# First-norm factors kept on chip in place of stored rows, and new engine orders, in a transformer block

**Trace summary.** The page is one execution under the profiler, slowest core; times in us unless marked ns, Lnnn a source line. Parts: engine busy times, 40 slices in busy tenths (PEclk is TensorE's granted clock), DMA queues, the critical chain, the costliest instruction groups (busy, mean ns, idle before and its releaser), DMA issues. The chain is left out here.

```text
span 2765.3 us, 46841 instructions
## 1 busy us (share of the span) xinstructions
PE 2571.4 (93%) x14174; PEld 1303.0 (47%) x14175; DVE 1779.8 (64%) x3810; ACT 1454.6 (53%) x2959; POOL 735.9 (27%) x1327
## 2 busy tenths in 40 slices
PE   8997999999999999999997887999884899999996
PEld 5664233333333333333332553444363677777775
DVE  5664888888888888888882776777455222222221
ACT  2343277777777777777776555777520122222221
POOL 5443000000000000000002664666454333333332
PEclk9999699999999999999999998999986999999998
DMA  6878643344444434444413778999673112112123
GB/s 188 247 219 243 83 65 58 54 63 66 68 68 68 64 55 58 62 68 68 68 21 92 227 215 160 169 167 171 145 221 116 29 30 32 32 31 34 30 33 79
DMA packets 488483, 274.33 MB, mean 99 GB/s; under 512 B 303168, under 2 KB 456784, under 8 KB 488112
## 3 DMA queue, kind: packets, MB, share of 16 engines
q1 hardware_dynamic: 466080, 238.36, 42.4%
q0 software_dynamic: 16192, 30.16, 5.8%
q10 hardware_dynamic: 6032, 3.62, 0.6%
HBM read 172.15 MB, written 103.31 MB: 100 GB/s over the span
## 5 line engine op out<-in xcount | busy, mean ns | idle before, releaser
L947 DVE TENSOR_REDUCE att_cross_neg_max<-att_cross_ps_s 128x1 f32<-128x401 f32 x2048 | 1027.8, 567 | 154.1 <-PE att_cross_ps_s L866 151.8
L1041 ACT ACTIVATE att_cross_probs<-att_cross_ps_st 128x512 f32<-128x512 f32 (+1 forms) x1664 | 879.8, 601 | 293.4 <-PE att_cross_ps_st L885 280.3
L866 PE MATMUL att_cross_ps_s<-att_cross_k_pack,att_cross_q_pack 96*128 96x401 bf16 x2048 | 656.5, 343 | 10.6 <-DVEq L933 10.2
L885 PE MATMUL att_cross_ps_st<-att_cross_q_pack,att_cross_k_pack 99*128 99x512 bf16 (+1 forms) x1664 | 630.9, 382 | 10.2 <-ACT att_cross_probs L1041 4.7
L900 PE MATMUL att_cross_ps_o<-att_cross_probs,att_cross_v_tiles 128*32 128x512 f32 (+1 forms) x3328 | 443.0, 605 | 0.1
L866 PEld LDWEIGHTS att_cross_ps_s<-att_cross_k_pack,att_cross_q_pack 96*128 96x128 bf16 x2048 | 201.3, 98 | 371.1 <-DVE att_cross_neg_max L947 242.2
L989 POOL CAST att_cross_neg_max_parts<-att_cross_neg_max_merged 128x16 bf16<-128x16 f32 x32 | 6.3, 196 | 1139.9 <-DVE att_cross_neg_max_merged L940 1139.9
L885 PEld LDWEIGHTS att_cross_ps_st<-att_cross_q_pack,att_cross_k_pack 99*128 99x128 bf16 (+1 forms) x1664 | 163.9, 99 | 308.0 <-ACT att_cross_probs L1041 191.7
L947 DVE TENSOR_REDUCE att_self_neg_max<-att_self_ps_s 128x1 f32<-128x128 f32 (+3 forms) x512 | 216.8, 484 | 84.2 <-PE att_self_ps_s L869 84.0
L2114 DVE COPY moe_hiddenT<-moe_ps_h 128x256 f32<-128x256 f32 x142 | 60.2, 424 | 296.9 <-PE moe_ps_h L2017 296.9
L1041 ACT ACTIVATE att_self_probs<-att_self_ps_st 128x256 f32<-128x256 f32 (+3 forms) x512 | 199.2, 437 | 74.4 <-PE att_self_ps_st L885 63.1
(11 more groups left out here) (220 smaller groups left out, 2882.8 us busy)
## 6 DMA issues: line engine op xcount, KB each, us to landing
att_cross_k_pack<-k_parts SPq DMA_DIRECT2D x32, 600.4 KB, 7.0
k_parts<-in_part SPq DMA_DIRECT2D x72, 256.0 KB, 4.0
att_cross_k_pack<-k_parts SPq DMA_DIRECT2D x32, 400.2 KB, 9.1
in_rows<-in_ctx_dram SPq DMA_DIRECT2D x24, 512.0 KB, 4.9
v_rows<-in_v_biased SPq DMA_DIRECT2D x24, 512.0 KB, 3.8
att_cross_v_tiles<-v_rows SPq DMA_DIRECT2D x128, 96.0 KB
out_rows<-att_cross_out_buf SPq DMA_DIRECT2D x32, 256.0 KB, 10.4
out_rows<-att_self_out_buf SPq DMA_DIRECT2D x32, 256.0 KB, 4.3
```

Of the source, the lines that this page charges most:

```text
L866: mm = nc.tensor.matmul(ps_s[bank][:, 0:w], qp[v.buf][0:SROWS, j, q * P:(q + 1) * P], kp[v.buf][0:SROWS, j, s:s + w], start=True, stop=not ...
L885: mm = nc.tensor.matmul(ps_st[bank_of_step[s]][0:rows, q0:SEQ], kp[u.buf][0:MROWS, j, t * P:t * P + rows], qp[u.buf][0:MROWS, j, q0:SEQ], ...
L947: nc.vector.tensor_reduce(nmax[v.odd][:, j * QT + q, i:i + 1], ps_s[bank][:, 0:w], AX.X, ALU.max, negate=True).then_inc(s_read, 1)
L1041: nc.scalar.activation(pr[0:rows, (u.odd * STEPS + s) % RING, q0:SEQ], ps_st[bank_of_step[s]][0:rows, q0:SEQ], ACT.Exp).then_inc(exp_done, 1)
```

**Old kernel.**

| | us |
|---|---|
| median of three runs (2763.69 to 2770.27) | 2764.47 |
| the profiled execution's own time | 2767.01 |
| its span in the profile | 2765.3 |
| TensorE busy over the span | 2571.4 |
| VectorE busy | 1779.8 |
| ScalarE busy | 1454.6 |
| GpSimd busy | 735.9 |

**Reference program.**

```python
x1 = x + xattn(layernorm(x), ctx, ctx, Wq, bq, Wk, bk, Wv, bv, Wo, bo)
h0 = layernorm(x1)                    # (x1 - mean) / sqrt(var + 1e-5)
# _L0_ffn_ref(h0, ...)
r  = h0 * rsqrt(mean(h0 * h0) + 1e-6) * g1
q, k, v = r @ wq, r @ wk, r @ wv      # q and k rotated by position
h  = h0 + causal_attention(q, k, v) @ wo
y  = h + moe(rmsnorm(h, g2), w_router, wg, wu, wd)   # top 2 of 8 experts
out = x1 + y
```

**Change tried.**

`project_self` no longer forms or stores `h0`. It keeps the factors of the first norm (1/std and -mean/std, eight columns a batch) in `first_norm`, and `finish_self` forms `h0` from the loaded `x1` with four activations a batch on ScalarE. The second scale, which came from the mean square of the normed rows (a square root of ScalarE, two products, a second square root, a product), now comes straight from the variance: 1/sqrt((1 + 1e-6) var + 1e-5 * 1e-6), beside 1/sqrt(var + 1e-5), so that both roots, both reciprocals and both products with the mean are made at once. SyncE, VectorE, ScalarE and GpSimd take their parts in new orders, and for k the middle and low bf16 parts are made one turn later. TensorE's order stays. Shortened at the "..." marks.

```diff
             def _(dve):
                 nc.vector.memset(keep["ln_eps"][:, :], LN_EPS)
                 nc.vector.memset(keep["rms_eps"][:, :], RMS_EPS)
+                nc.vector.memset(keep["both_eps"][:, :], RMS_EPS * LN_EPS)
                 dve.wait_ge(ident_in, 16)
                 nc.vector.tensor_copy(keep["ident_b"][:, :], keep["ident"][:, :])
                 for k, n in enumerate(order):
...
         on = p.sb("o_normed", [P, KC, SEQ])
         xb = p.sb("x_biased", [P, QT, DIM])
         x1 = p.sb("x1", [P, QT, DIM])
-        h0 = p.sb("h0", [P, QT, DIM])
         xr = p.sb("x_rms", [P, QT, DIM])
         norm = Norms(p)
-        scale = p.sb("norm_scale", [P, QT])
-        minus_mean = [p.sb(f"norm_minus_mean{i}", [P, QT]) for i in range(2)]
+        root = p.sb("norm_roots", [P, 2, QT])
+        factors = p.sb("norm_factors", [P, 2, 2, QT])
+        scale, minus_mean = factors[:, 0, :, :], factors[:, 1, :, :]
         xT = p.sb("xT", [P, KC, SEQ])
         t1 = [p.sb(f"rope_cos{w}", [P, KC, SEQ]) for w in range(2)]
         t2 = [p.sb(f"rope_sin{w}", [P, KC, SEQ]) for w in range(2)]
...
                     sp.dma_start(x1_rows[bass.ds(b * SEQ, SEQ), :].rearrange("(t p) d -> p t d", p=P), x1[:, :, :])\
                       .then_inc(x1_sent, 16)
 
-                def store_h0(b):
-                    sp.wait_ge(h0_ready, b + 2)
-                    sp.dma_start(h0_rows[bass.ds(b * SEQ, SEQ), :].rearrange("(t p) d -> p t d", p=P), h0[:, :, :])\
-                      .then_inc(h0_sent, 16)
-
                 def store_parts(w, b):
                     sp.wait_ge(low_ready[w], b + 2)
                     for a in range(3):
...
                     sp.wait_ge(sent[1], SENT * (batches - 2))
                     packs.load_kq(sp, Unit(0, b))
 
-                turns(sp, batches, ((5, store_k), (4, store_v), (3, store_h0), (4, store_q), (2, store_x1), (0, load)),
+                turns(sp, batches, ((2, store_x1), (5, store_k), (4, store_q), (3, store_v), (0, load)),
                       ((2, load_packs, 0),),
                       {2: lambda: first.send_late(sp), 3: lambda: sp.wait_ge(first.late_inv_sent, 16)})
                 sp.wait_ge(sent[0], SENT * (batches + 1))
                 packs.last_count = SENT * (batches + 1)
                 sp.wait_ge(v_sent, 16 * (batches + 1))
                 sp.wait_ge(x1_sent, 16 * (batches + 1))
-                sp.wait_ge(h0_sent, 16 * (batches + 1))
 
             @block.tensor
             def _(pe):
...
                     dve.wait_ge(xb_ready, b + 2)
                     dve.wait_ge(x1_sent, (b + 1) * 16)
                     dve.wait_ge(xr_ready, b + 1)
-                    dve.wait_ge(h0_ready, b + 1)
                     nc.vector.tensor_tensor(x1[:, :, :], ps_o[:, :, :], xb[:, :, :], ALU.add).then_inc(x1_ready, 1)
                     dve.drain()
                     norm.moments(nc, dve, x1).then_inc(mv_ready, 1)
 
-                def minus(out, factor):
-                    return nc.vector.scalar_tensor_tensor(out=out[:, :], in0=norm.mv[:, :, 0], scalar=-1.0,
-                                                          in1=factor[:, :], op0=ALU.mult, op1=ALU.mult)
-
-                def mean_square(b):
-                    dve.wait_ge(std_ready, b + 1)
-                    nc.vector.reciprocal(norm.rstd[:, :], norm.std[:, :])
+                def scales(b):
+                    dve.wait_ge(roots_ready, b + 1)
+                    dve.wait_ge(kept, b + 1)
+                    nc.vector.reciprocal(scale[:, :, :], root[:, :, :])
                     dve.drain()
-                    nc.vector.tensor_tensor(norm.square[:, :], norm.rstd[:, :], norm.rstd[:, :], ALU.mult)
-                    minus(minus_mean[0], norm.rstd)
-                    dve.drain()
-                    nc.vector.tensor_tensor(norm.ms[:, :], norm.square[:, :], norm.mv[:, :, 1], ALU.mult)\
-                      .then_inc(ms_ready, 1)
-
-                def both_scales(b):
-                    dve.wait_ge(rms_ready, b + 1)
-                    nc.vector.reciprocal(norm.rrms[:, :], norm.rms[:, :])
-                    dve.drain()
-                    nc.vector.tensor_tensor(scale[:, :], norm.rstd[:, :], norm.rrms[:, :], ALU.mult)
-                    dve.drain()
-                    minus(minus_mean[1], scale).then_inc(scale_ready, 1)
+                    nc.vector.scalar_tensor_tensor(out=minus_mean[:, :, :],
+                                                   in0=norm.mv[:, :, 0].unsqueeze(1).broadcast_to([P, 2, QT]),
+                                                   scalar=-1.0, in1=scale[:, :, :], op0=ALU.mult, op1=ALU.mult)\
+                      .then_inc(scale_ready, 1)
 
                 def rope(w, b):
                     dve.wait_ge(rope_done, b * 2 + w + 1)
...
                       .then_inc(rest_ready[w], 1)
 
                 turns(dve, batches, ((4, lambda b: rope(1, b)), (4, lambda b: subtract_high(0, b)), (2, residual),
-                                     (1, divide), (2, mean_square), (2, both_scales),
-                                     (4, lambda b: subtract_high(1, b)), (3, lambda b: rope(0, b))),
+                                     (2, scales), (3, lambda b: rope(0, b)), (1, divide),
+                                     (4, lambda b: subtract_high(1, b))),
                       first={1: lambda: first.shares.invert_late(dve)})
 
             @block.scalar
             def _(act):
                 act.sem_inc(xr_ready, 1)
                 act.sem_inc(v_ready, 1)
-                act.sem_inc(h0_ready, 1)
-
-                def deviation(b):
+                act.sem_inc(kept, 1)
+
+                def roots(b):
                     act.wait_ge(mv_ready, b + 1)
-                    nc.scalar.activation(norm.std[:, :], norm.mv[:, :, 1], ACT.Sqrt, bias=keep["ln_eps"][:, :])\
-                       .then_inc(std_ready, 1)
-
-                def root_mean_square(b):
-                    act.wait_ge(ms_ready, b + 1)
-                    nc.scalar.activation(norm.rms[:, :], norm.ms[:, :], ACT.Sqrt, bias=keep["rms_eps"][:, :])\
-                       .then_inc(rms_ready, 1)
+                    nc.scalar.activation(root[:, 0, :], norm.mv[:, :, 1], ACT.Sqrt, bias=keep["ln_eps"][:, :])
+
+                    nc.scalar.activation(root[:, 1, :], norm.mv[:, :, 1], ACT.Sqrt, bias=keep["both_eps"][:, :],
+                                         scale=1.0 + RMS_EPS).then_inc(roots_ready, 1)
 
                 def scale_rows(b):
                     act.wait_ge(scale_ready, b + 1)
                     for t in range(QT):
-                        last = nc.scalar.activation(xr[:, t, :], x1[:, t, :], ACT.Identity, scale=scale[:, t:t + 1],
-                                                    bias=minus_mean[1][:, t:t + 1])
+                        last = nc.scalar.activation(xr[:, t, :], x1[:, t, :], ACT.Identity, scale=scale[:, 1, t:t + 1],
+                                                    bias=minus_mean[:, 1, t:t + 1])
                     last.then_inc(xr_ready, 1)
 
-                def layer_norm(b):
-                    act.wait_ge(h0_sent, (b + 1) * 16)
-                    for t in range(QT):
-                        last = nc.scalar.activation(h0[:, t, :], x1[:, t, :], ACT.Identity, scale=norm.rstd[:, t:t + 1],
-                                                    bias=minus_mean[0][:, t:t + 1])
-                    last.then_inc(h0_ready, 1)
+                def keep_factors(b):
+                    nc.scalar.copy(keep["first_norm"][:, bass.ds(b * 2 * QT, 2 * QT)].rearrange("p (a t) -> p a t", a=2),
+                                   factors[:, :, 0, :]).then_inc(kept, 1)
 
                 def take_turned(b):
                     act.wait_ge(turned, b + 1)
...
                     act.wait_ge(rest_ready[w], b + 2)
                     nc.scalar.copy(parts[w][1][:, :, :], rest[w][:, :, :]).then_inc(mid_ready[w], 1)
 
-                turns(act, batches, ((4, lambda b: high(0, b)), (3, take_turned), (4, lambda b: middle(0, b)),
-                                     (4, lambda b: high(1, b)), (2, deviation), (2, root_mean_square),
-                                     (2, scale_rows), (4, lambda b: middle(1, b)), (3, take_v), (2, layer_norm)))
+                turns(act, batches, ((3, take_turned), (5, lambda b: middle(1, b)), (4, lambda b: middle(0, b)),
+                                     (2, roots), (2, scale_rows), (3, take_v), (4, lambda b: high(1, b)),
+                                     (2, keep_factors), (3, lambda b: high(0, b))))
 
             @block.gpsimd
             def _(pool):
...
                     pool.wait_ge(xb_ready, 2)
                     packs.set_early_ones(pool)
 
-                turns(pool, batches, ((4, lambda b: add_rotated(1, b)), (4, lambda b: low(0, b)), (1, add_bias),
-                                      (4, lambda b: low(1, b)), (3, lambda b: add_rotated(0, b))),
```

(37 more changed lines are left out.)

**Forecast.** TensorE was taken to set the self projection's pace (period 18.25 us to 15.6), with VectorE close behind. Gains of 13.5, 2.5 and 1.5 us, less 2 in the last projection, gave near 15.5 us faster: 2749 us, range 2740 to 2759.

**Effect.** New time over old: 0.9963, so close to no change.

The changed kernel took 2755.51 us (median of six runs, 2752.43 to 2762.79), the kernel before 2764.67 us (six runs): a ratio of 0.9963, 95% interval 0.9949 to 0.9978. It is 9.2 us faster; the prediction was 2749 us, 15.5 us faster, with a range from 2740 to 2759.

A forecast was written before the change was run, and what follows sets the result against it.

The forecast's parts named there:

- 17.5 us for the self projection: Self projection gain: 13.5 us over five shorter periods, 2.5 from the first batch's scales, 1.5 from first and last periods.
- 15.6 us by its estimate: Self projection period after the change, near TensorE's products alone (15.1 us), with VectorE close behind; 2.7 us less per period.
- the new orders: Self projection: ScalarE's copies stand right behind the products they wait for, bringing the period near TensorE's; no separate size.
- removed activations and stores: Self projection: four ScalarE activations of 593 ns a batch (2.1 us elapsed) and 0.5 MB of stores go.
- the round trip of the scale: Self projection: one round trip between ScalarE and VectorE is taken away; no size of its own.
- the first batch's scales: Start of self projection: these scales no longer stand behind the second batch's division, 2.5 us gained.
- 2 us lost to the activations that form the rows: Last projection: early batches wait for rows that land late, so the activations cost about 2 us in all.
- 1.6 us to spare: Last projection, later batches: the 2.1 us of activations fit between scaling and the next sum with about this much room.
- The strongest case for slower: Eight last-projection batches pay the activations in full (17 us), self projection gives only 8 back: 2773 us; slower 0.04.

**Why the time came out 9 us lower, and not 15.**

**The main cause.** The gain comes from the second scale's shorter chain: taken straight from the variance, it needs one trip between VectorE and ScalarE in place of two. The kernel before with that edit alone took 2750.87 us against 2765.90 (ratio 0.9945); it cut the self projection by 17.1 us up to its last k product, the whole change by 17.4. The whole change without it, the second scale in two steps again, was slower than the kernel before: 2774.77 us, ratio 1.0029. Up to the last k product the four kernels with the short chain took 134.9 to 136.5 us, the four with the long one 151.0 to 165.6, whatever their orders and stores. The chain from the variance to the scaled rows fell from 4.62 to 2.31 us a batch, and it lay on a loop of waits: from VectorE's sum over the scales, ScalarE's cast of k's middle part, GpSimd's parts and ScalarE's cast of q back to VectorE's next sum. With that edit alone TensorE's period, from one batch's transposes to the next's, fell from 18.25 to 15.95 us.

**The gain of the batches: size right, cause wrong.** The prediction summed 17.5 us for the self projection, and up to the last k product 17.4 were measured. Its way of sizing was right: the period comes near that of TensorE's own products, 15.6 us by its estimate, 15.5 on average over five in the changed kernel ((1606.98 - 1529.66) / 5). But it put the gain down to the new orders and to the removed activations and stores, and named the round trip of the scale as one item among several. That step failed, and that its size came out all the same is in part luck: by its reasons the orders and the activations alone should have given much of it. The new orders beside the removed work changed these batches by 0.4 us (135.23 us in the old orders, 134.86 in the new), less than the 1.7 us between two traces with the same orders. The prediction also put down 2.5 us to the first batch's scales, since in the new orders they no longer stand behind the second batch's division; from the first out product to the first transposes 3.5 us were gained (15.40 to 11.88), but 3.1 of them also with the edit of the scale alone (12.34), where the division still stands ahead. Keeping the factors in place of rows, alone, gave 1.3 us there and left the kernel a little slower (ratio 1.0014), since ScalarE, after the rows' activations, stood idle for GpSimd anyway. What should have been read from the trace is which instruction each wait on the loop leads back to, not how busy each engine was.

**The drain: not in the sum.** The prediction had no term for what follows the last k product. There the changed kernel takes 23.92 us where the old one took 18.89. For k the middle and low parts are made one turn later; in the drain nothing covers that, and the last k's first cast waited 7.07 us for the stores of the k before. All three kernels with the new orders and the old tiles show it: 24.00 us with the orders alone, 23.92 with the scale in two steps, 23.92 for the change. Where the last k had tiles of its own, so that this cast waited for no store, it was 20.91 us: 3.0 of the 5.0 were that wait. The other 2.0 are read from the timeline, a subtraction that waited 4.38 us for GpSimd's low part of the k before. The four kernels with the old orders took 18.84 to 18.90 us.

**The last projection: term too small.** The prediction had 2 us lost to the activations that form the rows; 3.5 were measured (100.76 to 104.24 us). Three of eight sums waited for them: the second and the third, which the prediction had as the early ones, and the last, where it saw 1.6 us to spare; that sum came 8.95 us behind the seventh in place of 7.22. Over all traces the stage took 100.8, 101.1 and 104.8 us with stored rows and 104.1 to 107.6 with formed ones, the means 102.2 and 105.8. No run changed this stage alone, so the 3.5 us are read from traces and not isolated: one trace with stored rows also took 104.8 us.

**The total.** 17.5 less 2 was predicted; 17.4 - 5.0 - 3.5 = 8.9 was read from the traces, and 9.2 us measured. The time lies inside the predicted range of 2740 to 2759 us by the width of the range: the sum had nothing for the drain, and its 5.0 us are most of what it was off by. The strongest case for slower, 17 us lost in the last projection and only 8 gained, did not come.

**The orders.** As a part of the change they give nothing clear in the batches (0.4 us) and cost 5.1 us in the drain, against the same work in the old orders. Their effect on the time itself is not clear of the noise (ratios 0.9950 and 0.9963, with intervals that overlap). Beside the old work they were far worse, ratio 1.0074: the rows' activations then waited 4.0 to 5.3 us a batch for a store, ahead of what TensorE needed. The edit of the scale alone makes the better kernel by the traces, with 18.90 us of drain and 101.05 of last projection; by the times (ratios 0.9945 and 0.9963, with intervals that overlap) that is not clear of the noise.

**What to carry to other kernels.**

Where several engines take their parts in a fixed order, follow each wait back until the loop closes, and price only what lies on it: 2.3 us a batch of a chain of four-column operations were worth 15 us here, while 2.1 us of activations and 0.5 MB of stores a batch were worth 1.3 us over the whole stage. A part moved to a later turn can cost nothing in the steady state and still be paid in the drain, as with the 5.0 us here, so time the drain by itself. Algebra that turns two dependent steps into one can be worth more than its busy time says: here it took 1.65 us a batch from VectorE and 2.3 from the period. And a combined change is worth taking apart: by the traces, what stood beside the scale here gave back 8 us of the 17 that the scale had won.

**What the runs showed of the hardware.**

A VectorE product with two operands in SBUF waited out the rest of GpSimd's instruction, small as it is. With the new orders and the scale in two steps, a product of 128x4 elements took 1.94 us and ended within 0.02 us of GpSimd's subtraction, where the same operation took 0.16 us with GpSimd idle (at 2007.55 in the last projection of the kernel before). A reciprocal of the same size, with one operand, took 0.18 us beside the same work of GpSimd. The one that started first wasn't held. In the changed kernel a subtraction begun inside GpSimd's add took 2.97 us, and ended 1.08 us after that add; one begun 0.24 us ahead of an add took 1.21 us:

```profile
1572.80 3.33 POOL L1366 TENSOR_TENSOR slf_roped<-slf_rope_cos,slf_rope_sin 128x1024 f32<-128x1024 f32 x1
1574.24 2.97 DVE L1294 TENSOR_TENSOR slf_roped_rest<-slf_roped,slf_roped_part 128x1024 f32<-128x1024 f32 x1 [0.32 <-ACT slf_roped_part L1341]
...
1579.53 1.21 DVE L1294 TENSOR_TENSOR slf_roped_rest<-slf_roped,slf_roped_part 128x1024 f32<-128x1024 f32 x1
1579.77 3.20 POOL L1366 TENSOR_TENSOR slf_roped<-slf_rope_cos,slf_rope_sin 128x1024 f32<-128x1024 f32 x1 [3.64 <-DVE slf_rope_sin L1287]
```

The Trainium skill, page "SBUF — State Buffer", section "SBUF: two separate sides", states this as an exclusive lock on a shared pair of ports, held for a whole instruction, for VectorE operations with two SBUF inputs against a GpSimd operation that reads SBUF; these rows agree, and the 1.94 us are its price for four columns.

The last projection varied from trace to trace by more than the change moved it: with stored rows 100.76 us in one and 104.77 us in another. Between 27 and 54 us into the stage the granted clock was 0.82 in the one and 0.77 in the other; whether the clock led to the waits or followed from them was not tried.
